# Two binary feed-forward layers of a macaron kernel: 32-bit products replaced by pairs of 16-bit products

## The edit

Both binary FFNs are computed with float16 operands. The weights become the signs alone, which float16 holds exactly; the activations are split into a high half (rounded to float16) and a low half (what the rounding left), so each float32 piece becomes two float16 products that add up in the same place. The scale of the first weights moves into the gelu's `scale`, that of the second into a row by which the result is multiplied (`alpha2_row`). The hidden activations are scaled up by a common factor ahead of the split; GpSimd makes their high half and adds the output bias to x, VectorE makes the low half. `binarize` computes signs, scales and that factor (with one maximum over all partitions on GpSimd). The pieces get new slots, the special order of group 1 (BURST) goes, and the first two groups' gelus become one instruction for each chunk.

```diff
 def binarize(nc, S):
...
+            @block.gpsimd
+            def _(pool):
+                pool.wait_ge(s_top, 1)
+                pool.partition_all_reduce(top[:, 1:2], top[:, 0:1], 128, bass.bass_isa.ReduceOp.max).then_inc(s_alltop, 1)
...
 def second_half(nc, S, out, s_store, tag):
...
+        nT16 = {k: [sb(f"nT_{k}_{e}", [128, 512], F16) for e in ("hi", "lo")] for k in BINARY}
+        H16 = {k: [[sb(f"h_{k}_{e}{c}", [128, 512], F16) for e in ("hi", "lo")] for c in range(FC)] for k in BINARY}
...
+                def hi_h(k, g, c):
+
+                    pool.wait_ge(s_h[k], ONE + FC * g + c + 1)
+                    pool.wait_ge(s_down[k], ONE + g)
+                    pool.tensor_scalar(H16[k][c][0][:, :], H[k][c][:, :], h_up[:, :], None, ALU.mult).then_inc(s_hhi[k], 1)
+
+                def add_bias(k, g):
+
+                    pool.wait_ge(s_xn[k], ONE + g + 1)
+                    pool.tensor_tensor(grp(g), grp(g), rows[:, 3, :].unsqueeze(1).broadcast_to([128, NB, D]),
+                                       ALU.add).then_inc(s_bias[k], 1)
...
-                        dve.tensor_copy(nT[k][g % 2][:, :], MISC[k][:, :]).then_inc(s_nT[k], 1)
+                        hi, lo = nT16[k]
+                        dve.tensor_copy(hi[:, :], MISC[k][:, :])
+                        dve.drain()
+                        dve.tensor_tensor(lo[:, :], MISC[k][:, :], hi[:, :], ALU.subtract).then_inc(s_nT[k], 1)
+
+                def v_lo_h(k, g, c):
+
+                    dve.wait_ge(s_hhi[k], FC * g + c + 1)
+                    hi, lo = H16[k][c]
+                    dve.scalar_tensor_tensor(lo[:, :], H[k][c][:, :], h_up[:, :], hi[:, :], ALU.mult,
+                                             ALU.subtract).then_inc(s_hlo[k], 1)
...
-                ins = nc.tensor.matmul(UP[k][c % len(UP[k])][:, s * 128:(s + 1) * 128], W1[k][:, c * 128:(c + 1) * 128],
-                                       nT[k][g % 2][:, s * 128:(s + 1) * 128], start=True, stop=True)
+                cols, part = slice(c * 128, (c + 1) * 128), slice(s * 128, (s + 1) * 128)
+                to = UP[k][c % len(UP[k])][:, part]
+                if k == "r":
+                    ins = nc.tensor.matmul(to, S["mlp1"][:, cols], nT["r"][0][:, part], start=True, stop=True)
+                else:
+                    nc.tensor.matmul(to, sign1[:, cols], nT16[k][0][:, part], start=True, stop=False)
+                    ins = nc.tensor.matmul(to, sign1[:, cols], nT16[k][1][:, part], start=False, stop=True)
...
-                    pe.wait_ge(s_h[k], ONE + FC * (g + 1))
+                    pe.wait_ge((s_h if k == "r" else s_hlo)[k], ONE + FC * (g + 1))
...
+                    hi, lo = H16[k][c]
+                    nc.tensor.matmul(MISC[k][:, part], hi[:, part], sign2[:, cols], start=(c == 0), stop=False)
+                    ins = nc.tensor.matmul(MISC[k][:, part], lo[:, part], sign2[:, cols], start=False,
+                                           stop=(c == FC - 1))
...
             SLOTS = {
                 "turn_a": [0, 1, 2, 3], "mix": list(range(4, 12)),
-                "up_a": list(range(12, 22)) + [50, 51, 52, 53, 54, 55],
-                "turn_p": [22, 23, 24, 25], "turn_r": [26, 27, 28, 29], "input": [30, 31, 32, 33],
-                "up_r": list(range(34, 50)), "down_r": list(range(56, 72)),
-                "down_a": list(range(72, 84)) + [88, 89, 106, 107], "turn_z": [84, 85, 86, 87],
-                "up_z": list(range(90, 106)), "down_z": list(range(110, 126)),
+                "up_a": [12, 13, 14, 15, 16, 17, 18, 27, 28, 29, 30, 47, 48, 49, 50, 51],
+                "turn_p": [19, 20, 21, 22], "turn_r": [23, 24, 25, 26],
+                "up_r": list(range(31, 47)), "down_r": list(range(52, 68)),
+                "down_a": list(range(68, 78)) + [82, 83, 84, 85, 102, 103], "turn_z": [78, 79, 80, 81],
+                "up_z": list(range(86, 102)), "input": [104, 105, 106, 107], "down_z": list(range(111, 127)),
             }
-            BURST, AT_ONCE = (1,), 16
...
-            GELU_A, GELU_R, GELU_Z = [16, 20, 54, 58], [38, 42, 46, 50], [94, 98, 102, 106]
+            GELU_A, GELU_R, GELU_Z = [16, 28, 51, 55], [35, 39, 43, 47], [90, 94, 98, 102]
```

More of the change, by code:

```diff
@@ L543, in layouts_second_half, with binary_memory @@
     }
+H_TOP = 8192.0
+def binary_memory(nc, ctx, S):
+    for n, shape, dt in (("sign1", [128, FC * 128], F16), ("sign2", [128, FC * 128], F16), ("alpha1", [128, FC], F32),
+                         ("alpha2_row", [128, D], F32), ("h_up", [128, 1], F32)):
+        S[n] = ctx.enter_context(nc.sbuf_tensor(n, shape, dt))
 def binarize(nc, S):
     with ExitStack() as ctx:
[L549 to L552, removed]
+        sb = lambda n, shape: ctx.enter_context(nc.sbuf_tensor(f"bin_{n}", shape, F32))
+        sgn, alpha, spread = sb("sgn", [128, 2, FC, 128]), sb("alpha", [128, FC + 1]), sb("spread", [128, 128])
+        bound, top, back = sb("bound", [128, FC]), sb("top", [128, 2]), sb("back", [128, 1])
+        banks = [ctx.enter_context(nc.psum_tensor(f"bin_turn{i}", [128, 512], F32)) for i in range(3)]
+        s_sign, s_bin, s_turn, s_top, s_alltop = (ctx.enter_context(nc.semaphore(n)) for n in
+                                                  ("signs", "spread", "bin_turned", "bound", "bound_of_all"))
         w1 = S["bin1"][:, :].rearrange("p (c d) -> p c d", d=D)
@@ L564, in _ @@
                 dve.tensor_reduce(alpha[:, 0:FC], w1, AX.X, ALU.add, apply_absolute_value=True)
+                dve.tensor_reduce(bound[:, :], S["chunk_bias"][:, 0:FC].unsqueeze(2), AX.X, ALU.add, apply_absolute_value=True)
+                dve.drain()
+                dve.tensor_scalar(S["alpha1"][:, :], alpha[:, 0:FC], 1.0 / D, None, ALU.mult)
+                dve.scalar_tensor_tensor(bound[:, :], alpha[:, 0:FC], 128.0 / D, bound[:, :], ALU.mult, ALU.add)
+                dve.drain()
+                dve.tensor_reduce(top[:, 0:1], bound[:, :], AX.X, ALU.max).then_inc(s_top, 1)
                 dve.tensor_reduce(alpha[:, FC:FC + 1], w2, AX.XY, ALU.add, apply_absolute_value=True)
                 dve.drain()
[L567 to L578, removed]
+                dve.tensor_scalar(spread[:, :], alpha[:, FC:FC + 1].broadcast_to([128, 128]), 1.0 / (FC * 128), None,
+                                  ALU.mult).then_inc(s_bin, 1)
                 rows = S["rows"]
@@ L582, in _ @@
                 dve.tensor_scalar(rows[:, 3, :], rows[:, 3, :], 0.5, None, ALU.mult)
-                for i, n in enumerate(("bin1", "bin2")):
+                dve.wait_ge(s_alltop, 1)
+                dve.tensor_scalar(top[:, 1:2], top[:, 1:2], 1e-20, None, ALU.max)
+                dve.drain()
+                dve.reciprocal(S["h_up"][:, :], top[:, 1:2])
+                dve.tensor_scalar(back[:, :], top[:, 1:2], 0.5 / H_TOP, None, ALU.mult)
+                dve.drain()
+                dve.tensor_scalar(S["h_up"][:, :], S["h_up"][:, :], H_TOP, None, ALU.mult)
+                for i, n in enumerate(("sign1", "sign2")):
                     dve.wait_ge(s_turn, i + 1)
                     dve.tensor_copy(S[n][:, :], banks[i][:, :])
+                dve.wait_ge(s_turn, 3)
+                dve.tensor_scalar(S["alpha2_row"][:, :], banks[2][:, 0:128], back[:, :], None, ALU.mult)
             @block.tensor
@@ L589, in _ @@
                 for i in range(2):
-                    pe.wait_ge(s_bin, i + 1)
+                    pe.wait_ge(s_sign, i + 1)
                     for c in range(FC):
@@ L594, in _ @@
                     last.then_inc(s_turn, 1)
+                pe.wait_ge(s_bin, 1)
+                nc.tensor.transpose(banks[2][:, 0:128], spread[:, :], S["ident"][:, :]).then_inc(s_turn, 1)
 def second_half(nc, S, out, s_store, tag):
@@ L624, in second_half @@
         root = {k: sb(f"root_{k}", [128, 2, NB]) for k in NORMS}
+        BINARY = ("a", "z")
         xn = {k: [sb(f"xn_{k}", [128, NB, D])] * 2 for k in ("a", "r", "z")}
         xn["p"] = [sb(f"xn_p{i}", [128, NB, D]) for i in range(2)]
-        nT = {k: [sb(f"nT_{k}", [128, 512])] * 2 for k in ("a", "r", "z")}
+        nT = {"r": [sb("nT_r", [128, 512])] * 2}
         nT["p"] = [sb(f"nT_p{i}", [128, 512]) for i in range(2)]
+        nT16 = {k: [sb(f"nT_{k}_{e}", [128, 512], F16) for e in ("hi", "lo")] for k in BINARY}
+        H16 = {k: [[sb(f"h_{k}_{e}{c}", [128, 512], F16) for e in ("hi", "lo")] for c in range(FC)] for k in BINARY}
         state = [sb(f"state{i}", [128, 512]) for i in range(2)]
@@ L640, in second_half @@
         UP = {"a": up_pre, "r": up_post, "z": up_post + up_pre}
-        W1 = {"a": S["bin1"], "r": S["mlp1"], "z": S["bin1"]}
-        W2 = {"a": S["bin2"], "r": S["mlp2"], "z": S["bin2"]}
+        sign1, sign2, alpha1, alpha2_row, h_up = (S[n] for n in ("sign1", "sign2", "alpha1", "alpha2_row", "h_up"))
         BIAS = {"a": 0, "r": FC, "z": 0}
@@ L653, in second_half @@
         s_x = {k: sem(f"x_{k}") for k in FFNS}
+        s_hlo = {k: sem(f"h_lo_{k}") for k in BINARY}
```

(98 more changed lines are left out.)

## The program it belongs to

```python
def _L1_ffn_ref(x, w1, b1, w2, b2):               # w1 [512, 128], w2 [128, 512], float32
    # _binarize(w): mean(|w|) of each row, times sign(w)
    h = gelu(einsum('bsd,hd->bsh', x, _binarize(w1)) + b1, approximate=False)
    return einsum('bsh,dh->bsd', h, _binarize(w2)) + b2

def _reference_tuple_inner(x, A, Bm, C, D, ln_w, ln_b, W1, b1, W2, b2):
    ...
    def step(state, inp):                         # 1024 steps, state [4, 32]
        xb_t, xd_t = inp
        state = jnp.tanh(state @ A.T + xb_t)
        out = state @ C.T + xd_t
        return (state, out)
    ...
    y = _layernorm(out_seq + x, ln_w, ln_b)
    h = jax.nn.gelu(jnp.einsum('bth,fh->btf', y, W1) + b1, approximate=False)
    return y + jnp.einsum('btf,hf->bth', h, W2) + b2

x = x + 0.5 * _L0_ffn_ref(_layernorm(x), ...)     # attention with a mixture of experts
x = x + _L0_attn_ref(_layernorm(x), ...)          # hierarchical attention
x = x + 0.5 * _L0_ffn_ref(_layernorm(x), ...)
x = x + 0.5 * _L1_ffn_ref(_layernorm(x), ...)     # "a", the first binary FFN
x = x + _L1_attn_ref(_layernorm(x), ...)          # "p" and "r", the recurrent layer and its MLP
x = x + 0.5 * _L1_ffn_ref(_layernorm(x), ...)     # "z", the second binary FFN
```

## Where the time went without the edit

| what | value |
|---|---|
| median of the timed runs | 2224.86 us |
| profiled execution, its span | 2224.9 us |
| TensorE busy / ScalarE / VectorE / GpSimd | 83% / 39% / 45% / 9% |
| first to last scan step: 1346 us to the end of the span | some 880 us, the last group's work behind it included |
| granted TensorE clock, 1400 to 2150 us | 0.50 |
| tanh of the scan, L1006 | 163 ns, x1024 |
| one VectorE pass over 128x512 float32, L761 | 692 ns |
| largest share of the chain of waits | issue, 38% |

### Profiler output for the unedited kernel

How to read it: one execution, slowest core, us unless ns; L and a number is a source line. 1 busy time by engine, 2 the same in 40 slices (tenths; PEclk the granted TensorE clock), 3 DMA queues, 4 the chain that set the end, 5 groups by cost and what they waited for, 6 DMA issues and landing times. The chain is left out here.

```text
span 2224.9 us, 37410 instructions
## 1 busy us (share of the span) xinstructions
PE 1851.9 (83%) x13672; PEld 1372.4 (62%) x13672; DVE 1009.9 (45%) x3005; ACT 862.7 (39%) x2377; POOL 193.9 (9%) x314
## 2 busy tenths in 40 slices
PE   1889896848858588558898977799999999999886
PEld 1666675447556485546666765576777777766665
DVE  3666754775866778746666642111111111111102
ACT  1434442745546456424353432232323232323231
POOL 1211201001010010012121100000000000000000
PEclk8999996969879799779999985555555555555556
DMA  6000000000000000000000000000000000000000
GB/s 156 1 1 0 0 1 1 2 1 3 2 1 3 2 2 2 1 1 1 1 0 1 1 1 1 1 1 5 1 6 1 5 1 5 1 5 1 5 1 10
DMA packets 12015, 13.03 MB, mean 6 GB/s; under 512 B 1648, under 2 KB 10640, under 8 KB 11280
## 3 DMA queue, kind: packets, MB, share of 16 engines
q1 hardware_dynamic: 11840, 10.77, 1.8%
HBM read 8.67 MB, written 2.10 MB: 5 GB/s over the span
## 5 line engine op out<-in xcount | busy, mean ns | idle before, releaser
L1006 ACT ACTIVATE r_state<-r_scan 32x4 f32<-32x4 f32 x1024 | 166.9, 163 | 592.6 <-PE r_scan L941 589.3
L941 PEld LDWEIGHTS r_scan<-r_state,rnnA 128*32 128x32 f32 x2048 | 186.3, 141 | 253.3 <-issue 153.6
L941 PE MATMUL r_scan<-r_state,rnnA 128*32 128x4 f32 x2048 | 275.4, 205 | 52.1 <-ACT r_state L1006 52.1
L286 PEld LDWEIGHTS f_down<-moe,f_hT 128*128 128x128 f32 x2048 | 251.3, 194 | 56.9 <-issue 54.0
L277 PE MATMUL f_up<-f_x2T,moe 128*128 128x512 f32 x512 | 248.8, 610 | 11.6 <-ACT f_hT L193 11.6
L286 PE MATMUL f_down<-moe,f_hT 128*128 128x128 f32 x2048 | 254.0, 278 | 0.0
L463 DVE SCALAR_TENSOR_TENSOR x_all<-f_down,f_weight,x_all 128x128 f32 (+1 forms) x512 | 144.1, 344 | 166.6 <-PE f_down L286 163.9
L193 ACT ACTIVATE f_hT<-f_up 128x512 f32<-128x512 f32 x256 | 149.9, 598 | 139.0 <-PE f_up L277 137.6
L1618 DVE TENSOR_TENSOR att_big<-at_ring,att_big 128x512 f16<-128x512 f32 x192 | 123.9, 685 | 49.2 <-ACT att_big L1300 48.4
L277 PEld LDWEIGHTS f_up<-f_x2T,moe 128*128 128x128 f32 x512 | 90.5, 195 | 90.0 <-issue 63.5
L1300 ACT ACTIVATE att_big<-at_ring 128x512 f16<-128x512 f32 x192 | 111.4, 596 | 66.5 <-PE at_ring L1433 64.6
(11 more groups left out here) (241 smaller groups left out, 3202.2 us busy)
## 6 DMA issues: line engine op xcount, KB each, us to landing
x_all<-in_x SPq DMA_DIRECT2D x4, 512.0 KB, 6.1
moe<-in_moe SPq DMA_DIRECT2D x2, 1024.0 KB, 7.1
out<-x_all SPq DMA_DIRECT2D x8, 256.0 KB, 2.3
bin<-in_bin SPq DMA_DIRECT2D x2, 256.0 KB, 7.6
mlp<-in_mlp SPq DMA_DIRECT2D x2, 256.0 KB, 6.0
att_big<-in_att_wq SPq DMA_DIRECT2D x1, 512.0 KB, 11.2
att_big<-in_att_wk SPq DMA_DIRECT2D x1, 512.0 KB, 13.2
att_big<-in_att_wv SPq DMA_DIRECT2D x1, 512.0 KB, 14.9
```

What stands on the lines that cost most here:

```text
L286: last = nc.tensor.matmul(down[e % 2][:, s * 128:(s + 1) * 128], hT[c % H_RING][:, s * 128:(s + 1) * 128], w2[:, c * 128:(c + 1) * 128], s ...
L941: nc.tensor.matmul(scan[b][0:STATE, NB * t:NB * (t + 1)], rnnA[:, :], last, start=False, stop=(t == 127), skip_group_check=True).then_inc( ...
L1006: nc.scalar.activation(state[b][0:STATE, NB * t:NB * (t + 1)], scan[b][0:STATE, NB * t:NB * (t + 1)], ACT.Tanh).then_inc(s_tanh, 1)
```

## On the chip

Run time went down by 6.5%.

After the change the kernel takes 2080.6 us (median of two runs, 2080.03 and 2081.16), against 2224.86 us before: a ratio of 0.9351, with a 95% interval of 0.9324 to 0.9378. The profiled executions span 2078.1 and 2224.9 us.

What follows compares the result with a forecast made beforehand. The prediction took TensorE to set the pace through the scan's fixed slots. From 2225 us it took 141 us saved and added 18 us given back (14 in the groups, 4 in ramp and tail): 2102 us, between 2062 and 2148.

Steps and rivals of the forecast that it cites:

- The direction: Whole kernel: faster by over 2%, chance 0.93; within 2%, 0.05; slower by over 2%, 0.02.
- the products: Binary FFN pieces in the scan: 416 slots, each 0.34 us shorter with 16-bit products, 141 us saved.
- the size of a 16-bit instruction: Scan slots: each takes half its 32-bit counterpart, the pair some 0.36 us, giving a step of 0.56 to 0.61 us.
- The prediction's lower bound of 0.52 us: Scan step: not under 0.52 us, the step with no piece, bound by the round trip through tanh.
- Given back inside the scan: Shorter slots hide less of VectorE and GpSimd, and the split adds passes: 2 us for each of seven groups, 14 us.
- The normalisation ahead of the second FFN: Ahead of the second FFN in the scan: about 6 us, its cover shrinking to ten slots of 0.57 us.
- Ramp and tail: Before and behind the scan: 4 us net lost for the maximum over partitions and the splits.
- The strongest way to the other side: Scan slots stay at 0.92 us and added passes make about 2245 us; slower by over 2% had chance 0.02.

## Review

### Why the time was inside the forecast, and where the forecast was wrong

The forecast was 2102 us (2062 to 2148) and faster; measured were 2080.6 us. The direction and the cause held, but three sizes were off, and one error worked against the other two: the products saved some 25 us more than forecast, the scan gave back 2 us and not 14, and the ramp and the tail lost 15 us more. That the time came out as near as 21 us is in part luck, since the last error hid much of the first two.

**The main cause.** A float32 piece of a binary FFN held TensorE so long that the scan's step was 0.93 us; the pair of 16-bit products lets it fall to 0.53 us, on the round trip through the tanh. That is where the gain lies: the scan became 167.5 us shorter, and the ramp and the tail took part of it back. With the products alone put back to float32, and slots, splits and scales left as changed, the kernel took 2255.0 us and the scan 828.1 us in place of 663.6: 164.6 us, 0.396 us for each of 416 slots. The same table of slots with float32 products moved the scan by 3 us only.

**The step that failed most: the size of a 16-bit instruction.** The prediction gave each half of its 32-bit counterpart, 0.36 us for the pair and a step of 0.56 to 0.61 us, and so 0.34 us and 141 us saved. The step fell to 0.53 us, 0.40 us less. Doing the two products twice lengthened the step by 0.213 us, to 0.74: a 16-bit product takes 0.106 us, where a 32-bit instruction takes 0.36 us with its weight load. The weight load may be why half was wrong: in the scan it takes 313 ns on average for a 32-bit instruction of these pieces, and 103 to 115 ns for a 16-bit one. No run changes the load alone, so this reason is not shown.

On such products the Trainium skill, page "TensorE: Matmul & The Clock Gate", section "What you observe", gives a gap of about 107 ns between 128x128x128 products in bf16 while they run in their slow state; the 0.106 us for float16 here, at a granted clock of 0.50, agree. By the Trainium skill, the same page, section "Weight-path perf modes — Fast Weight Load (FWL) and DoubleRow", the fast load is on for 128 weights of a type other than FP32, and the load times here point the same way.

**What bounds the step now.** The prediction's lower bound of 0.52 us, the bare round trip, is what decided. With one 16-bit product in place of two the step was 0.52 us and the kernel 2072.2 us. The pair sits where two limits meet: TensorE's own need is 0.53 us, worked out from a run with the two products done twice (a step's second 16-bit product starts 0.28 us in, and the next scan product follows the last 16-bit one by 0.25 us), and the round trip is 0.52. With one product in place of two the scan gained only 2.6 us more.

**Given back inside the scan: 14 us forecast, 2 us seen.** The argument was that shorter slots hide less of VectorE and GpSimd. That is true of the old slots: with 16-bit products in the slots of before, TensorE stood 2.9 us ahead of the second FFN's way down in each of seven groups, and the kernel took 2104.4 us. The new table puts the four input pieces and one more empty slot there, and two more pieces between the second FFN's transposes and its way up. After the change, steps with a transpose have a median of 0.607 us, as before; what is left is the first product of each way down of the second FFN, whose step takes 0.81 to 0.88 us in place of 0.53, some 2 us over seven groups. The normalisation ahead of the second FFN, which the prediction summed to about 6 us, takes 4.7 us from its update to the end of its last pass, before and after the change, and the ten slots ahead of the transposes last 5.3 us. So the prediction read the slots but priced the cover as too short; it allowed a cost that the table had mostly removed.

**Ramp and tail: 4 us forecast, 18.7 us measured.** From the first sign of the weights to the first tanh the kernel takes 57.6 us in place of 41.7, and the tail 50.5 in place of 47.6. The prediction set 4 us net for the maximum and the splits there, and named no duration of GpSimd's for either. With the products put back to float32 the ramp took 63.6 us and the tail 56.1, so the additions cost some 30 us in the two, of which the cheaper products gave back 12. The maximum over the partitions costs 7.3 us: with a constant in its place the kernel took 2071.3 us, and GpSimd came to its next instruction 0.08 us after VectorE's statistics and not 4.6. The high halves on GpSimd cost 5.6 us there: with ScalarE making them in the first two groups the kernel took 2075.2 us. TensorE's clock may hold a part of the rest of the ramp's loss, some 3 us: its mean granted clock there was 0.58 in place of 0.71. After waits of 5.7 and 7.7 us, the 16-bit products of the first two groups' ways down followed each other by 0.106 us at the lower level, and those of the way up between them by 0.056 us at the upper one; over the 64 products down that is 3.2 us, an estimate; no run tests it, and before the change some of this work ran at the lower level too. Behind the scan no run changed the passes; there TensorE waits 6.5 us for VectorE's last low half ahead of its last way down, where before the change it waited 1.2 us for the last gelu. Ahead of the scan and behind it little hides such passes, while inside the scan they cost some 2 us.

**The strongest way to the other side** was a 16-bit product as dear as a 32-bit one, and 2245 us. The 0.106 us rule it out; the time that it named is close to what the kernel takes with float32 products and all the rest of the change, 2255.0 us.

### What to carry to other kernels

Where other work hides behind a serial chain, price its pieces against the chain's own round trip: a cheaper piece pays until the step reaches that floor, and hardly beyond it. A cheaper piece also shortens the cover in time of everything that is scheduled by slots, so passes added with it need new slots; the same change with the old slots gave up 24 us here. Count the ramp and the tail apart from the steady part, since passes that are nearly free in the one lie on the path in the others.

### What the runs showed of the hardware

- GpSimd's scaling pass over 128x512 from float32 to float16 takes 1.6 to 1.7 us on average in the scan; ScalarE's copy with a scale, of the same shape and types, takes 0.72 us in the ramp.
- VectorE's low half takes 0.75 us alone and 1.17 us while GpSimd's pass runs; four norm passes of the ramp took 2.85 us beside GpSimd's and 1.11 us without. The Trainium skill, page "SBUF — State Buffer", section "Who interferes with whom", says that a VectorE instruction with two SBUF inputs contends with a GpSimd instruction that reads SBUF. By the same section of the Trainium skill the port pair that the two engines share is an exclusive lock. The contention shows here; a lock held for the whole instruction doesn't, since a low half began 0.09 us behind a GpSimd pass (1354.75 to 1356.34 us in the trace of after) and ended ahead of it, at 1356.01.
- After its maximum over the partitions GpSimd's next instruction started 9.4 us later, and 4.6 us after what it waited for.
